# First experts with w1 as the stationary operand, router logits inside cross attention, and paced late weights

### Which function is being tuned?

```python
# layer 0, ffn: 8 experts, top 2 of softmax(logits); 256 -> 512 -> 256
h = jax.nn.relu(jnp.einsum('bsh,hf->bsf', x, w1[e]) + b1[e])
y = jnp.einsum('bsf,fh->bsh', h, w2[e]) + b2[e]
out = out + w[..., None] * y
...
# layer 1, cross attention: 64 context rows; similarity, softmax, mean, one projection
Sim = (encoder_hc @ w1)[:, :, None] + (decoder_hq @ w2)[:, None, :] + jnp.einsum('bid,bjd->bij', encoder_hc * w3, decoder_hq) + b_sim[0]
hcq = feats @ W_qv + b_qv
...
# layer 1, ffn: a shared expert and 8 routed ones, top 2; 256 -> 688 -> 256
scores = jax.nn.softmax(xt @ gate_w.T, axis=-1)
jax.nn.silu(x @ wg) * (x @ wu) @ wd
```

### Which lines change?

In the first experts ScalarE copies the tile's w1 to one of two fixed buffers, which become the stationary operand; the row tile moves, h comes out turned, the bias b1 is kept per partition, and relu reads h from SBUF. The logits stage is gone: cross attention norms, turns and multiplies the rows of finished sequences two and three sequences behind, in a PSUM bank of its own, and loads the shared expert's weights. Its loops are unrolled, its small weights are loaded during the first experts, and the products of the context with W_qv come after the first similarity. The two late experts' weights are issued in six pieces, each behind two more scattered row tiles.

```diff
 # l0_experts
-                    for k in range(KT):
-                        last = pe.matmul(h_ps[:, j, :], xT[:, j, k * P:(k + 1) * P], w1[:, e, k, :], start=k == 0, stop=k == KT - 1)
+                    pe.wait_ge(w1_here, i + 1)
...
+                    for c in range(C):
+                        for k in range(KT):
+                            last = pe.matmul(h_ps[:, j, c * P:(c + 1) * P], w1_of[:, j, k, c * P:(c + 1) * P], xT[:, j, k * P:(k + 1) * P],
+                                             start=k == 0, stop=k == KT - 1)
                     last.then_inc(h_done, 1)
-                if kind or 1 <= i <= N:
-                    pe.wait_ge(h_kept, i)
-                    after(pe, ht_kept, i - 2)
-                    for c in range(C):
-                        last = pe.transpose(ht_ps[:, 1 - j, c * P:(c + 1) * P], h[:, 1 - j, c * P:(c + 1) * P], g.ident[:, :])
-                    last.then_inc(h_turned, 1)
...
+                if kind or i < N:
+                    after(act, h_done, i - 1)
+                    act.activation(w1_of[:, j, :, :], w1[:, experts[place + 2], :, :], ACT.Copy).then_inc(w1_here, 1)
                 if kind or 1 <= i <= N:
-                    act.wait_ge(h_turned, i)
+                    act.wait_ge(h_kept, i)
                     after(act, y_done, i - 2)
-                    act.activation(hT[:, 1 - j, :], ht_ps[:, 1 - j, :], ACT.Relu).then_inc(ht_kept, 1)
+                    act.activation(hT[:, 1 - j, :], h[:, 1 - j, :], ACT.Relu).then_inc(hT_kept, 1)
 # l1_ffn
-        with ExitStack() as early:
-            logits(nc, io, g, "r1", early, L, True, "L1_ffn_gate_w", None, constants, load_own, {})
...
-            for e in range(E - LATE, E):
-                load(e, late_loaded)
+            for n, e in enumerate(range(E - LATE, E)):
+                load(e, late_loaded, EARLY + 2 * PIECES * n)
 # l1_cross_attention
-            pe.wait_ge(loaded, 48)
-            pe.wait_ge(consts, 4)
+            pe.wait_ge(consts, KT)
...
             turn_attention(0)
+            project_context()
             weighted_mean(0, 0)
...
+            for b in range(B):
+                j, ahead = b % 2, within(b + 1)
                 attended(b)
+                turn_routed(b - 3, 1)
...
                 output(b, j, 0)
                 if ahead:
                     similarity(b + 1, 1 - j)
+                logit(b - 3)
                 output(b, j, 1)
...
+                turn_routed(b - 2, 0)
                 output(b, j, 3)
...
+            turn_routed(B - 3, 1)
+            logit(B - 3)
+            for r in range(B - 2, B):
+                for k in range(KT):
+                    turn_routed(r, k)
+                logit(r)
...
+                routed_stats(b - 1)
                 for i in range(2):
                     dve.wait_ge(out_done, b * 2 + i + 1)
```

More of the change, by code:

```diff
@@ L209, in setup @@
     g.tile_rows = sb("tile_rows", [1, SLOT_TILES], I32)
+    g.w_sim, g.b_sim = sb("w_sim", [P, 3, KT]), sb("b_sim", [P, 1])
+    g.sim_loaded = ctx.enter_context(nc.semaphore("sim_loaded"))
     g.slots_x = nc.dram_tensor("slots_x", [(E * EXPERT_TILES + E) * P, D], F32, kind="Internal").ap()
@@ L1486, in gpsimd, with l0_experts @@
         pool.wait_ge(consts, ROW_CONSTS)
-def l0_experts(nc, g, w1, w2, b1, b2, loaded, biases, late):
+def l0_experts(nc, io, g, w1, w2, b1, b2, loaded, biases, late):
     F = 2 * D
@@ L1498, in l0_experts @@
         ps = lambda name, shape: ctx.enter_context(nc.psum_tensor("e0_" + name, shape, F32))
-        xt_ps, h_ps, ht_ps, y_ps = ps("xt_ps", [P, BANK]), ps("h_ps", [P, 2, BANK]), ps("ht_ps", [P, 2, BANK]), ps("y_ps", [P, 2, BANK])
+        xt_ps, h_ps, y_ps = ps("xt_ps", [P, BANK]), ps("h_ps", [P, 2, BANK]), ps("y_ps", [P, 2, BANK])
         xin, xT = sb("xin", [P, AHEAD, D]), sb("xT", [P, 2, D])
+        w1_of = sb("w1_of", [P, 2, KT, F])
         h, hT, y = sb("h", [P, 2, F]), sb("hT", [P, 2, F]), sb("y", [P, 2, D])
         x_in = [sem(f"x_in{j}") for j in range(AHEAD)]
-        x_turned, x_kept, h_done, h_kept, h_turned, ht_kept = (sem(n) for n in ("x_turned", "x_kept", "h_done", "h_kept", "h_turned", "ht_kept"))
+        x_turned, x_kept, h_done, h_kept, hT_kept, w1_here = (sem(n) for n in ("x_turned", "x_kept", "h_done", "h_kept", "hT_kept", "w1_here"))
         y_done, y_kept, y_out = sem("y_done"), sem("y_kept"), [sem(f"y_out{j}") for j in range(2)]
@@ L1524, in _ @@
             late.sync_slopes()
+            sp.dma_start(g.w_sim[:, :, :], io["L1_xattn_w_sim"].rearrange("(f k p) -> p f k", f=3, p=P),
+                         allow_slow_non_contiguous=True).then_inc(g.sim_loaded, 16)
+            sp.dma_start(g.b_sim[:, :], io["L1_xattn_b_sim"].partition_broadcast(P)).then_inc(g.sim_loaded, 16)
             def steps(i, place, u, kind):
@@ L1580, in _ @@
         def _(act):
+            act.wait_ge(loaded, 16 * 2 * E)
+            experts = []
             def steps(i, place, u, kind):
                 j = place % 2
+                if place == 0:
+                    experts[:] = load_experts(act, g, u)
+                if kind or i < N:
+                    after(act, h_done, i - 1)
+                    act.activation(w1_of[:, j, :, :], w1[:, experts[place + 2], :, :], ACT.Copy).then_inc(w1_here, 1)
                 if kind or 1 <= i <= N:
-                    act.wait_ge(h_turned, i)
+                    act.wait_ge(h_kept, i)
                     after(act, y_done, i - 2)
-                    act.activation(hT[:, 1 - j, :], ht_ps[:, 1 - j, :], ACT.Relu).then_inc(ht_kept, 1)
+                    act.activation(hT[:, 1 - j, :], h[:, 1 - j, :], ACT.Relu).then_inc(hT_kept, 1)
             over_tiles(act, N, steps)
@@ L1611, in steps @@
                     dve.wait_ge(h_done, i + 1)
-                    after(dve, h_turned, i - 1)
-                    dve.tensor_tensor(h[:, j, :], h_ps[:, j, :], b1[:, experts[place + 2], :], ALU.add).then_inc(h_kept, 1)
+                    after(dve, hT_kept, i - 1)
+                    dve.tensor_tensor(h[:, j, :].rearrange("p (c q) -> p c q", c=C), h_ps[:, j, :].rearrange("p (c q) -> p c q", c=C),
+                                      b1[:, experts[place + 2], :].unsqueeze(2).broadcast_to([P, C, P]), ALU.add).then_inc(h_kept, 1)
                 if kind or i + 1 < N:
@@ L1761, in _, with after_rows, load @@
         def _(sp):
-            def load(e, done):
+            def after_rows(t):
+                if t is not None:
+                    sp.wait_ge(placed[t % UNROLL], 32 * (t // UNROLL + 1))
+            def load(e, done, rows=None):
+                behind = lambda n: None if rows is None else rows + 2 * n
+                after_rows(behind(0))
                 sp.dma_start(wgu[:, e, :, 0, :], io["L1_ffn_wg"][e].rearrange("(k p) f -> p k f", p=P)).then_inc(done, 16)
+                after_rows(behind(1))
                 sp.dma_start(wgu[:, e, :, 1, :], io["L1_ffn_wu"][e].rearrange("(k p) f -> p k f", p=P)).then_inc(done, 16)
+                after_rows(behind(2))
                 sp.dma_start(wd[:, e, 0:C - 1, :], io["L1_ffn_wd"][e][0:(C - 1) * P, :].rearrange("(c p) d -> p c d", p=P)).then_inc(done, 16)
@@ L2499, in _, with __init__, sync, gpsimd @@
                 add_to_x(B - 1, i)
-def l1_cross_attention(nc, io, g):
+class OwnFront:
+    def __init__(self, nc, ctx, io):
+        self.nc, self.io = nc, io
+        F = io["L1_ffn_sg"].shape[1]
+        self.C = -(-F // P)
+        self.last = F - (self.C - 1) * P
+        sb = lambda name, shape, dt=F32: ctx.enter_context(nc.sbuf_tensor("own_" + name, shape, dt, side="right"))
+        sem = lambda name: ctx.enter_context(nc.semaphore("own_" + name))
+        self.gu, self.d = sb("gu", [P, KT, 2, F]), sb("d", [P, self.C, D])
+        self.L = sb("L", [P, NT, E])
+        self.rank_i, self.tiles_i = sb("rank_i", [P, E], I32), sb("tiles_i", [P, E], I32)
+        self.tile_no_i = sb("tile_no_i", [1, SLOT_TILES], I32)
+        self.ready, self.loaded, self.gate_loaded = sem("ready"), sem("loaded"), sem("gate_loaded")
+    def sync(self):
+        sp, io, C, last = self.nc.sync, self.io, self.C, self.last
+        sp.wait_ge(self.ready, 1)
+        sp.dma_start(self.gu[:, :, 0, :], io["L1_ffn_sg"].rearrange("(k p) f -> p k f", p=P)).then_inc(self.loaded, 16)
+        sp.dma_start(self.gu[:, :, 1, :], io["L1_ffn_su"].rearrange("(k p) f -> p k f", p=P)).then_inc(self.loaded, 16)
+        sp.dma_start(self.d[:, 0:C - 1, :], io["L1_ffn_sd"][0:(C - 1) * P, :].rearrange("(c p) d -> p c d", p=P)).then_inc(self.loaded, 16)
+        sp.dma_start(self.d[0:last, C - 1, :], io["L1_ffn_sd"][(C - 1) * P:, :]).then_inc(self.loaded, 16)
+    def gpsimd(self, g):
+        pool = self.nc.gpsimd
+        pool.memset(self.d[:, self.C - 1, :], 0.0).then_inc(self.ready, 1)
+        pool.iota(self.rank_i[:, :], [[-1, E]], base=E, channel_multiplier=0).then_inc(self.ready, 1)
+        pool.iota(self.tile_no_i[:, :], [[1, SLOT_TILES]], base=0, channel_multiplier=0).then_inc(self.ready, 1)
```

(148 more changed lines are left out.)

40 lines of the change are left out of this document (11 added, 29 removed).

### What did one profiled run look like?

One profiled execution on the slowest core, in us unless ns is written; L12 is line 12 of the kernel. 1 busy time (PEld: TensorE's weight loads), 2 busy tenths in 40 slices (PEclk: granted clock), 3 DMA queues, 4 the chain that ended last, 5 costly groups with the idle time before them and its releaser, 6 DMA issues. The chain is left out here.

```text
span 2581.7 us, 35711 instructions
## 1 busy us (share of the span) xinstructions
PE 2279.2 (88%) x10946; PEld 1595.8 (62%) x10947; DVE 1162.8 (45%) x3360; ACT 706.0 (27%) x1372; POOL 637.0 (25%) x804
## 2 busy tenths in 40 slices
PE   7996888739999578988888789898999999999998
PEld 4763555527777344555555467775777777777776
DVE  4553887633333356666665345543222222222234
ACT  2222554301111234444444312111122222222211
POOL 1112767754000323333322200105400000000053
PEclk9997998759999769899989889878999999999999
DMA  9910000222222243333333000153201111111033
GB/s 323 386 63 1 1 7 27 92 85 67 64 64 65 72 86 68 68 81 83 83 75 67 8 14 5 35 197 135 70 31 33 33 33 33 33 32 32 23 102 95
DMA packets 146745, 185.23 MB, mean 72 GB/s; under 512 B 21122, under 2 KB 114882, under 8 KB 146370
## 3 DMA queue, kind: packets, MB, share of 16 engines
q1 hardware_dynamic: 132722, 148.60, 19.9%
q0 software_dynamic: 12288, 33.57, 4.2%
q10 hardware_dynamic: 1616, 1.57, 0.2%
HBM read 75.42 MB, written 74.19 MB: 58 GB/s over the span
## 5 line engine op out<-in xcount | busy, mean ns | idle before, releaser
L1866 PE MATMUL e_up_ps<-e_wgu,e_xT 128*128 x1136 | 340.1, 452 | 0.0
L1972 DVE TENSOR_TENSOR e_h<-e_act_g,e_up_ps 128x344 f32<-128x344 f32 x206 | 105.5, 512 | 488.5 <-PE e_ht_ps L1873 396.5
L2405 DVE CUSTOM_DVE_ANT_0 a_s_ps<-a_s_ps,a_causal 128x512 f32<-128x512 f32 (+3 forms) x512 | 240.9, 514 | 120.8 <-PE a_s_ps L2190 112.7
L1899 ACT ACTIVATE e_act_g<-e_up_ps 128x344 f32<-128x344 f32 x206 | 94.3, 458 | 688.8 <-DVE e_h L1972 380.8
L1866 PEld LDWEIGHTS e_up_ps<-e_wgu,e_xT 128*128 128x128 f32 x1136 | 215.8, 190 | 102.2
L2329 ACT ACTIVATE a_prob<-a_st_ps 128x512 f32<-128x512 f32 (+1 forms) x384 | 198.0, 523 | 296.4 <-PE a_st_ps L2207 287.6
L1821 POOL DMA_INDIRECT e_wgu<-slots_y,slot x64 | 60.7, 948 | 653.3 <-DMA slots_y<-e_y 599.9
L2190 PE MATMUL a_s_ps<-a_ks,rf_qs 68*128 68x512 f32 (+3 forms) x512 | 157.7, 376 | 56.5 <-DVE a_most L2405 43.6
L2207 PE MATMUL a_st_ps<-rf_qs,a_ks 128*128 128x512 f32 (+3 forms) x512 | 188.2, 418 | 15.6 <-DMA rf_qs<-a_m_lo 12.3
L1882 PE MATMUL e_y_ps<-e_wd,e_hT 128*128 x852 | 195.6, 379 | 0.0
L2117 POOL TENSOR_SCALAR_AFFINE_SELECT a_prob<-a_prob 128x256 f32<-128x256 f32 x256 | 101.5, 421 | 368.7 <-ACT a_prob L2329 366.8
(11 more groups left out here) (417 smaller groups left out, 3832.1 us busy)
## 6 DMA issues: line engine op xcount, KB each, us to landing
slots_x<-zero_row SPq DMA_DIRECT2D x4, 8448.0 KB, 50.6
e_xin<-slots_x SPq DMA_DIRECT2D x142, 128.0 KB, 2.0
slots_y<-e_y SPq DMA_DIRECT2D x142, 128.0 KB, 1.7
e_w<-in_L_ffn_w SPq DMA_DIRECT2D x16, 512.0 KB, 9.7
rf_qs<-a_hi SPq DMA_DIRECT2D x32, 256.0 KB, 5.4
a_ks<-a_hi SPq DMA_DIRECT2D x32, 256.0 KB, 5.3
rf_qs<-a_lo SPq DMA_DIRECT2D x32, 256.0 KB, 6.6
a_ks<-a_lo SPq DMA_DIRECT2D x32, 256.0 KB, 7.1
```

The source lines that it names most:

```text
L1866: last = pe.matmul(up_ps[:, 2 * half_ + u_, 0:H], xT[:, j, k * P:(k + 1) * P], up[:, k, u_, half_ * H:(half_ + 1) * H], start=k == 0, stop ...
L1899: act.activation(act_g[:, :], up_ps[:, 2 * half_, 0:H], ACT.Silu).then_inc(gated, 1)
L1972: dve.tensor_tensor(h[:, half_ * H:(half_ + 1) * H], act_g[:, :], up_ps[:, 2 * half_ + 1, 0:H], ALU.mult).then_inc(h_kept, 1)
L2405: last = dve.tensor_tensor_reduce(s_ps[:, u % 2, off:off + cols], s_ps[:, u % 2, off:off + cols], causal[:, S - cols:], 1.0, -3.0e38, ALU. ...
```

### How fast was the old version?

| | |
|---|---|
| median of 3 | 2585.24 us (2581.9 to 2585.29) |
| profiled execution | 2583.42 us, span 2581.7 us, granted clock 0.927 |
| TensorE products busy | 2279.2 us (88%), weight loads 1595.8 us |
| VectorE / ScalarE / GpSimd busy | 1162.8 / 706.0 / 637.0 us |
| e_h_ps, first product of the first experts | 284 instructions, mean 600 ns |
| e_y_ps, second product there | 568 instructions, mean 379 ns |
| relu on ScalarE, 128x512 | 71 instructions, mean 597 ns |

### What was predicted before the run?

The prediction took TensorE, or what feeds it, to bound all four places changed. Gains of 28 + 15 + 6 + 9 = 58 us gave 2527 us, range 2510 to 2546.

### Faster or slower?

Run time went down by 1.5%.

The changed kernel takes 2540.68 us (median of 8 executions, 2535.02 to 2549.38), the kernel before 2581.72 us in the same comparison. The ratio is 0.9846, with an interval from 0.9826 to 0.9867: 41 us or 1.5% faster. The forecast was a gain of 58 us, to 2527 us.

The account below looks back on a forecast made before the run.

Parts of the forecast that it names:

- Main cause: First experts: TensorE has no idle time, and removing the four turns of the relu rows gains 71 x 0.40 = 28 us.
- the strongest argument for slower: First experts: w1's copy does not hide behind ScalarE's relu, 1.5 us more per tile, ending near 2605 us; slower 0.03.
- Router logits: After cross attention: 50.7 us become an 18 us tail, with 13 us TensorE and 5 us VectorE allowed; net gain 15 us.
- Start of cross attention: Cross attention's start: VectorE's 7.68 us wait for weights shrinks because the small ones come earlier; gain 6 us.
- Late weights: Last stage: pacing 4 MB of weights that crowd row scatters removes most of TensorE's 7.9 us wait; gain 9 us.

### Why the forecast of 2527 us was 14 us too low

The changed kernel took 2540.7 us against 2581.7, so 41 us were gained where 58 were forecast (from 2585.2, the time known then); the sign was right, and so were the two largest parts. With 2% as the least that is called faster, the chance of 0.95 given to that was too high: 1.5% came.

**Main cause, right.** Most of the gain is the four turns of the relu rows that the first experts no longer make, forecast at 28 us (71 tiles at 0.40 us). Between the first and the last start of their first product lie 264.1 us, before 289.0: 24.9 us. With this part of the change alone the same stretch took 264.0 us and the kernel 2554.9 us, against 2577.9 without it (ratio 0.9885, 0.9829 to 0.9941). A tile's period fell from 4.10 to 3.73 us and not to 3.70, since sixteen short products with a weight load each take 1.78 us where four long ones took 1.72 (between the first start and the last lie 70 periods, and 70 x 0.37 is 25.9 us; the last 1.0 us was not traced to a line). The copy of w1, which was the strongest argument for slower, takes 1.04 us of ScalarE (forecast 1.2) and lies under the products: TensorE stood 2.6 us in all 71 tiles. The 2605 us given for that case was added up wrongly: 71 tiles at 1.5 us more are 106.5 us, on top of 2527 that is 2633; the 2605 takes the gain of the turns twice.

**Router logits, right in the main.** Forecast was a net 15 us: a stage of 50.7 us becomes a tail of 18, and the loop gets 18 longer. The traces show a tail of 19.25 and a loop 15.5 longer, so 16.0 net. With the logits alone changed the kernel gained 13 us by its ratio (0.9948, 0.9921 to 0.9975), 10 us by the medians. The work is not less: the loop has 127 more products. It moved from a stage in which TensorE was granted a clock of 0.55 into one at 0.99, and its products there and in the tail are busy for 29.4 us where they were for 41.1. How much of the rest is waiting that is now covered, no run separates. That the very end of the kernel gets some 3 us longer with this part was not forecast.

**Start of cross attention, wrong size.** Forecast was 6 us, since VectorE had waited 7.68 us for weights. The wait went, but the stage up to the first attended product is only 1.7 us shorter (31.75 against 33.47). TensorE's first product there came 6.2 us earlier, as forecast. The step that failed is to count that as the stage's gain without following TensorE's order to the end of the stage. The products of the context with W_qv moved behind the first attention weights, where they lie in series for 10.7 us; at their old place they had held the next step back by only 7.6 us. And the granted clock was 0.68 over the stage (0.76 before): the two steps that follow first, the turn of the normed rows and the similarity, took 1.97 and 3.67 us where they had taken 1.09 and 2.00.

**Late weights, wrong cause.** Forecast were 9 us: TensorE's 7.9 us wait in the last stage was laid to 4 MB of weights that crowd the row scatters. The weights are paced now, and the wait is 7.7 us; from the last stage's first instruction to its first sorted product pass 156.1 us, before 155.4, and 155.1 with the logits alone changed and the weights not paced. With the weights let go later still, the DMA engines were busy for only 0.25 of the 15 us ahead of the wait's end (1.00 before the change, 0.70 after), and TensorE still waited 7.62 us. With GpSimd made to pause between scatters, this wait fell to 0.70 us. So it goes with the unbroken series of scatters, which the change left as it was. The failed step: two things stood side by side in the trace, and the one that was easier to see, a DMA share of 1.00, was taken for the cause.

**Not forecast.** The last part of the kernel, the same code in both, was 2.7 us longer in the profiled execution. It is 153.8 to 155.7 us in the four traces with the new cross attention and 151.7 and 152.3 in the two without, so it goes with that part of the change; the cause stays open. Ahead of the first experts and behind them 5.4 us were gained in stretches of which the change touches little, of these 2.2 us where the granted clock was 1.00 and had been 0.66. Such shifts appear in single traces; no run isolates them.

Summed by the traces: 24.9 + 16.0 + 1.7 - 0.8 + 5.4 - 2.7 = 44.5 us, the difference of the profiled spans; the medians differ by 41.0. Of the 17 us that are missing, ten are the late weights, four the start of cross attention and three the first experts; what is left cancels.

### What carries over to other kernels?

Where a product's result has to be turned before the next product, let the weights be the stationary operand and the rows the moving one: sixteen products of 128 columns with their weight loads took 1.78 us, four of 512 took 1.72, and 0.44 us of turns per tile went away. Work of a short stage in which TensorE is granted little over half its clock can be worth moving into a busy loop, even if it is no less there: here 16 us in the traces and 10 to 13 us in the whole time. Before a wait is written down as a gain, follow each engine's order to the end of the stage and see what becomes the longest chain once it is gone; and before a crowded DMA is called the cause of a wait, look for a place where the wait stands and the crowd does not.

### What did the runs show that was not expected?

Long series of indirect transfers from GpSimd come with late signals from TensorE. VectorE waits for a TensorE instruction that the trace shows done long before: it goes on 9.6 us after the shown end near the end of 22 scatters at 1.27 us each, 9.5 us with the weights out of the way, 8.2 us behind 18 scatters, 4.7 us behind 12. Gathers do it too: in the changed kernel a series of 16 begins at 2405.38 us, and VectorE, which stands for 10.65 us, goes on 6.1 us after the shown end of the turns (timeline, end of the kernel):

```profile
2415.49 0.82 PE L1767 MATMUL e_ht_ps<-ident,e_h 128*128 128x128 f32 x6
...
2422.46 0.51 DVE L1866 TENSOR_TENSOR e_h<-e_act_g,e_up_ps 128x344 f32<-128x344 f32 x1 [10.65 <-remote]
```

In series of six no such wait was seen. Is TensorE late there, or its signal? The trace also holds the times at which each semaphore rose, which no view prints. Around the wait before row tile 8 the signals of the turns, of the next row tile's turn and of the second product rose at 1738.33, 1738.37 and 1738.50 us, all within 0.17 us. But the second product's twelve parts alone take 2.75 us, and TensorE begins them after the turns. So the turns were done at least 2 us before their signal rose: that much at least is the signal's. How the rest divides stays open, and so does the way in which a series of transfers holds signals back.

The wait costs twice. Behind the 7.70 us of idle time TensorE is granted a clock of 0.70 on average for the next group, part of it at 1.2 GHz (starts 0.57 us apart and not 0.29), and its 16 products take 6.91 us; behind a wait of 0.70 us the same 16 take 4.89 us.
